# A group's finish placed between the turnings of the next group's outputs, with the maxima turned first

## The diff under test

A group's `finish` is no longer run at its own end. Its first tile stands ahead of the maxima in the next group's `turn_out`, its other tiles between the turnings of that group's outputs; then the projection of the group before follows, and only then the preparation. The maxima are turned before the outputs. The bank of `finish` and `project_out` is now 4. After the last group, `finish_all` and `project_out` run once more. ScalarE copies the maxima, then the tokens, then takes part in the preparation; VectorE adds the last group's result before the preparation. In the groups, `turn_out` is generated once for each possible number of tiles of the group before, and a branch on a register picks one.

```diff
 # TensorE, attend
-                        pe.wait_ge(x_added, groups + 1)
+                        pe.wait_ge(t_free, pe.snap(n_t) + 2)
...
                     if m == 0:
-                        pe.wait_ge(v4_full, groups + 1)
+                        pe.wait_ge(v4_full, begun + 1)
+                        wait_count(pe, x_added, n_g, 1)
...
+            def finish(q, tq, expert):
+                if expert:
+                    t = nc.tensor.matmul(bank[4][:, :], ON[:, q, :], GT[:, q, :], start=(q == 0), stop=(q == tq - 1))
+                else:
+                    t = nc.tensor.transpose(bank[4][:, q * P:(q + 1) * P], ON[:, q, :], ident[:, :])
+                if q == tq - 1:
+                    t.then_inc(u_full, 1)
+
+            def finish_ready(tq, expert):
+                pe.wait_ge(o_free, pe.snap(n_c) + 1)
+                pe.wait_ge(t_free, pe.snap(n_t) + 2)
+                wait_count(pe, x_added, n_g, 1)
+                if expert:
+                    pe.reg_add(n_e, n_e, tq)
+                    wait_count(pe, gt_built, n_e)
+
+            def turn_out(tq, last_tq, expert, next_maxima=True):
+                if last_tq:
+                    finish_ready(last_tq, expert)
+                    finish(0, last_tq, expert)
+                if next_maxima:
+                    wait_count(pe, s_free, n_s)
+                    wait_count(pe, m_free, n_m)
+                    turn_maxima()
                 pe.wait_ge(o_free, pe.snap(n_c) + 2)
-                wait_count(pe, u_kept, n_g, 1)
-                wait_count(pe, x_added, n_g, 1)
                 for q in range(tq):
+                    if 0 < q < last_tq:
+                        finish(q, last_tq, expert)
                     pe.reg_add(n_t, n_t, 1)
                     wait_count(pe, t_free, n_t)
...
 # TensorE, context
-                turn_out(TB)
-                if not last:
-                    wait_count(pe, m_free, n_m)
-                    turn_maxima()
+                if last:
+                    turn_out(TB, TB, False, False)
+                    project_out(0, False)
+                else:
+                    with pe.If(b > 0):
+                        turn_out(TB, TB, False)
+                    with pe.Else():
+                        turn_out(TB, 0, False)
+                    with pe.If(b > 0):
+                        project_out(0, False)
                     with pe.If(b < B - 3):
                         context_prepare()
-                finish(b, TB, False)
-                project_out(b, False)
...
             context(B - 1, True)
+            finish_all(TB, False)
+            project_out(0, False)
...
 # TensorE, group
-                turn_out(v)
-                wait_count(pe, m_free, n_m)
-                turn_maxima()
+                for w in range(v + 1):
+                    with pe.If(pe.snap(t_last) == w):
+                        turn_out(v, w, True)
+                with pe.If(this > 0):
+                    project_last()
                 with pe.If(this < NG - 3):
                     prepare_sized(group_at((this + 3) % NG), tiles((this + 3) % NG), v)
-                finish(this, v, True)
-                project_out(pe.snap(group_at(this) % E), True)
+                pe.reg_mov(t_last, v)
+                pe.reg_mov(e_last, pe.snap(group_at(this) % E))
...
+            for w in range(1, TB + 1):
+                with pe.If(pe.snap(t_last) == w):
+                    finish_all(w, True)
+            project_last()
...
 # ScalarE, group
                 attend(v, v)
                 keep_maxima()
+                with act.If(this > 0):
+                    keep_tokens()
                 with act.If(this < NG - 3):
                     expert_prepare((this + 3) % NG)
-                keep_tokens()
...
 # VectorE, group
                 normalise_out(v, dve.snap((this % 4) * 8 + TB))
+                with dve.If(this > 0):
+                    add_last()
+                dve.reg_mov(b_last, dve.snap(group_at(this) // E))
                 with dve.If(this < NG - 3):
                     expert_prepare((this + 3) % NG)
                 with dve.If(this < NG - 4):
                     one_hot((this + 4) % NG)
-                add_out(batch, gates[:, 3:4])
```

More of the change, by code:

```diff
@@ L776, in _ @@
             n_c = counter(pe, "n_c")
+            n_a = counter(pe, "n_a")
             n_t = counter(pe, "n_t")
@@ L815, in attend @@
                 before_m = pe.snap(n_m)
-                groups = pe.snap(n_g)
+                begun = pe.snap(n_a)
                 held = [None, None, None]
@@ L872, in attend @@
                     pe.wait_ge(m_free, before_m + (held[2][1] + 1))
+                pe.reg_add(n_a, n_a, 1)
                 pe.reg_add(n_s, n_s, n_pairs)
@@ L875, in attend @@
                 pe.reg_add(n_m, n_m, m_pairs)
-            def turn_out(tq):
+            def finish(q, tq, expert):
[20 more added lines that the diff above has]
+                    turn_maxima()
                 pe.wait_ge(o_free, pe.snap(n_c) + 2)
-                wait_count(pe, u_kept, n_g, 1)
-                wait_count(pe, x_added, n_g, 1)
                 for q in range(tq):
+                    if 0 < q < last_tq:
+                        finish(q, last_tq, expert)
                     pe.reg_add(n_t, n_t, 1)
@@ L929, in context_prepare @@
                 nc.tensor.matmul(bank[1][:, :], Wqk[:, 0, :], xT, start=True, stop=True).then_inc(q_full, 1)
[L931 to L943, removed]
             def project_out(e, expert):
@@ L949, in project_out @@
                     w = Wo[:, bass.ds(e, 1), :].rearrange("p e d -> p (e d)") if expert else cWo[:, :]
-                    t = nc.tensor.matmul(bank[7][:, i * D:(i + 1) * D], Usb[:, i * P:(i + 1) * P], w, start=True, stop=expert)
+                    t = nc.tensor.matmul(bank[4][:, i * D:(i + 1) * D], Usb[:, i * P:(i + 1) * P], w, start=True, stop=expert)
                     if not expert:
-                        t = nc.tensor.matmul(bank[7][:, i * D:(i + 1) * D], ones[0:1, :], cBo[:, :], start=False, stop=True)
+                        t = nc.tensor.matmul(bank[4][:, i * D:(i + 1) * D], ones[0:1, :], cBo[:, :], start=False, stop=True)
                 t.then_inc(y_full, 1)
@@ L973, in context, with finish_all @@
                 attend(b, TB, 2, None if last else (b + 1, TB, K, 2))
-                turn_out(TB)
-                if not last:
-                    wait_count(pe, m_free, n_m)
-                    turn_maxima()
+                if last:
[8 more added lines that the diff above has]
+                        project_out(0, False)
                     with pe.If(b < B - 3):
                         context_prepare()
-                finish(b, TB, False)
-                project_out(b, False)
+            def finish_all(tq, expert):
+                finish_ready(tq, expert)
+                for q in range(tq):
+                    finish(q, tq, expert)
             with pe.Fori(0, B - 1, 1) as b:
@@ L1099, in _, with project_last @@
             g = counter(pe, "g")
+            t_last = counter(pe, "t_last")
+            e_last = counter(pe, "e_last")
+            def project_last():
+                project_out(pe.snap(e_last, min_val=0, max_val=E - 1), True)
             def group(v, last):
@@ L1303, in keep_tokens @@
                 wait_count(act, u_full, a_u, 1)
-                nc.scalar.copy(Usb, bank[6][:, :]).then_inc(u_kept, 1)
+                nc.scalar.copy(Usb, bank[4][:, :]).then_inc(u_kept, 1)
             for b in range(2):
@@ L1313, in _ @@
                     keep_maxima()
+                with act.If(b > 0):
+                    keep_tokens()
                 with act.If(b < B - 3):
                     context_prepare()
-                keep_tokens()
+            keep_tokens()
             act.wait_ge(ln_var, 4)
@@ L1361, in group @@
                 attend(v, v)
+                this = act.snap(a_g, min_val=0, max_val=NG - 1)
                 keep_maxima()
-                this = act.snap(a_g, min_val=0, max_val=NG - 1)
+                with act.If(this > 0):
+                    keep_tokens()
                 with act.If(this < NG - 3):
                     expert_prepare((this + 3) % NG)
-                keep_tokens()
                 act.reg_add(a_g, a_g, 1)
@@ L1618, in add_out @@
                 xb = X2[:, bass.ds(dve.snap(b * S), S)]
-                nc.vector.scalar_tensor_tensor(out=xb, in0=bank[7][:, :], scalar=gate, in1=xb, op0=ALU.mult, op1=ALU.add)\
+                nc.vector.scalar_tensor_tensor(out=xb, in0=bank[4][:, :], scalar=gate, in1=xb, op0=ALU.mult, op1=ALU.add)\
                     .then_inc(x_added, 1)
@@ L1677, in context @@
                         feed_context((b + 3) % B)
-                add_out(b, gates[:, 1:2])
+                if last:
+                    add_out(b - 1, gates[:, 1:2])
+                else:
+                    with dve.If(b > 0):
+                        add_out((b + (B - 1)) % B, gates[:, 1:2])
```

(8 more changed lines are left out.)

## The program it belongs to

```python
x = x + tanh(g_xattn[0]) * attention(layernorm(x), ctx_768)
x = x + tanh(g_ffn[0])   * quantised_ffn(layernorm(x))
# third: 16 heads of 8 features against the context
q, k, v = x @ w_q + b_q, context @ w_k + b_k, context @ w_v + b_v
out = softmax(q k^T / sqrt(8)) v            # per batch and head
x = x + tanh(g_xattn[1]) * (out @ w_o + b_o)
# fourth: 4 experts, each attends among the tokens routed to it (top 2)
for e in range(4):
    order = argsort(~member, stable=True)    # the expert's tokens first
    xg = take(x, order)                      # x: the normalised input
    q, k, v = xg @ wq[e] + bq[e], xg @ wk[e] + bk[e], xg @ wv[e] + bv[e]
    att = softmax(where(valid, 0.5 * q k^T, -1e9))
    y = (att v) @ wo[e] + bo[e]
    out = out.at[bidx, order].add(wg[..., None] * y)
```

## The kernel as it stood

| | |
|---|---|
| median of three executions | 1190.42 us |
| the profiled execution | 1200.37 us |
| its span | 1198.7 us |
| TensorE matmul busy | 803.0 us (67%) |
| VectorE busy | 623.1 us (52%) |
| ScalarE busy | 458.3 us (38%) |
| GpSimd busy | 186.8 us (16%) |
| mean granted TensorE clock | 0.811 |
| chain that ended last | PE 47%, ACT 15%, issue 14%, DVE 11%, DMA 5% |

### Profiler output for the unedited kernel

One profiled execution on the slowest core, in us unless ns is written; L12 is line 12 of the kernel. 1 busy time (PEld: TensorE's weight loads), 2 busy tenths in 40 slices (PEclk: granted clock), 3 DMA queues, 4 the chain that ended last, 5 costly groups with the idle time before them and its releaser, 6 DMA issues.

```text
span 1198.7 us, 18243 instructions
## 1 busy us (share of the span) xinstructions
PE 803.0 (67%) x4531; PEld 388.8 (32%) x4567; DVE 623.1 (52%) x1133; ACT 458.3 (38%) x626; POOL 186.8 (16%) x223
## 2 busy tenths in 40 slices
PE   4675604436788743557737888758796878878775
PEld 2453204222333323444424444323323223232212
DVE  6325895353343236554345656547585764757501
ACT  1211751104455432122214444405351644636473
POOL 7000000100100010023222223303212204020200
PEclk9955856557898886556768889869997999999998
DMA  2000000244130100111332333314150502200001
GB/s 76 1 0 1 0 0 1 23 41 44 17 26 2 28 1 10 24 38 26 41 33 34 35 34 39 38 23 43 25 49 8 53 2 33 26 2 0 2 1 37
DMA packets 49509, 27.39 MB, mean 23 GB/s; under 512 B 16757, under 2 KB 49310, under 8 KB 49438
## 3 DMA queue, kind: packets, MB, share of 16 engines
q1 hardware_dynamic: 47989, 26.04, 17.8%
q10 hardware_dynamic: 1449, 0.40, 0.1%
HBM read 5.30 MB, written 1.05 MB: 5 GB/s over the span
## 4 chain that ended last, share of the span: by engine, by line
PE 47%; ACT 15%; issue 14%; DVE 11%; DMA 5%; SPq 4%; DVEq 3%; POOLq 1%; POOL 1%; ACTq 0%
PE bank L852 12%; ACT arena L1290 10%; PE bank L838 8%; PE bank L789 7%; DMA KS<-arena 3%; PE bank L938 3%; PE bank L1048 3%; PE bank L950 2%; PE bank L757 2%; SPq L400 2%; PE bank L886 2%; SPq L401 2%; DVE arena L1577 2%; DVE arena L1387 1%; DMA QS<-arena 1%
## 5 line engine op out<-in xcount | busy, mean ns | idle before, releaser
L1577 DVE TENSOR_REDUCE arena<-bank 128x2 f32<-128x1024 f32 (+4 forms) x290 | 310.2, 1085 | 123.7 <-PE bank L789 118.1
L1290 ACT ACTIVATE arena<-bank 128x1024 f32<-128x1024 f32 (+1 forms) x290 | 280.5, 990 | 200.3 <-PE bank L838 185.3
L789 PE MATMUL bank<-KS,QS 125*128 (+2 forms) x848 | 177.1, 315 | 70.5 <-ACT arena L1290 35.9
L838 PE MATMUL bank<-QS,KS 128*128 (+1 forms) x690 | 171.8, 345 | 21.1 <-DMA QS<-arena 10.1
L852 PE MATMUL bank<-arena 128*9 128x512 f32 (+3 forms) x1440 | 156.0, 512 | 29.9 <-ACT arena L1290 24.4
L789 PEld LDWEIGHTS bank<-KS,QS 125*128 (+1 forms) x848 | 82.3, 103 | 165.8 <-issue 125.4
L838 PEld LDWEIGHTS bank<-QS,KS 128*128 (+1 forms) x720 | 58.9, 99 | 158.4 <-issue 130.2
L886 PE MATMUL bank<-ident,arena 128*128 128x128 f32 x212 | 34.9, 307 | 50.3 <-issue 29.2
L1606 DVE RECIPROCAL arena<-bank 128x16 f32<-128x16 f32 x53 | 13.4, 252 | 106.1 <-PE bank L886 106.1
L539 POOL TENSOR_TENSOR arena<-arena 128x256 f32<-128x256 f32 (+1 forms) x27 | 24.9, 921 | 278.0 <-ACT arena L1256 278.0
L1048 PE MATMUL bank<-arena 128*128 128x128 bf16 (+3 forms) x188 | 44.6, 399 | 32.0 <-issue 32.0
(11 more groups left out here) (250 smaller groups left out, 972.8 us busy)
## 6 DMA issues: line engine op xcount, KB each, us to landing
QS<-arena SPq DMA_DIRECT2D x48, 128.0 KB
KS<-arena SPq DMA_DIRECT2D x24, 128.0 KB
QS<-arena SPq DMA_DIRECT2D x30, 64.0 KB
KS<-arena SPq DMA_DIRECT2D x30, 64.0 KB
QS<-arena SPq DMA_DIRECT2D x12, 96.0 KB
KS<-arena SPq DMA_DIRECT2D x12, 96.0 KB
Wraw<-in_L_ffn_wq_dram SPq DMA_DIRECT2D x17, 64.0 KB, 1.8
Wraw<-in_L_ffn_wk_dram SPq DMA_DIRECT2D x17, 64.0 KB, 1.9
```

What stands on the lines that cost most here:

```text
L789: t = nc.tensor.matmul(ring[max_slot(j)][:, b, jj * (512 // mh):jj * (512 // mh) + n], QS[0:MAXR, bass.ds(at + (h * HS + qt * P), P)], KS[ ...
L838: t = nc.tensor.matmul(ring[score_slot(x)][:, b, jj * N:(jj + 1) * N], KS[:, bass.ds(at + (h * HS + kt * P), P)], QS[:, bass.ds(at + h * H ...
L1290: nc.scalar.activation(to, ring[score_slot(x)][:, :, 0:hp * N], ACT.Exp).then_inc(s_free, 1)
L1577: nc.vector.tensor_reduce(mrun[:, at:at + 2 * mh].rearrange("p (b j) -> p b j", b=2), ring[max_slot(j)][:, :, :].rearrange("p b (j k) -> p ...
```

## A guess before measuring

TensorE carries group after group with boundaries of about 15 us, of which only its idle time can go. Terms 9 + 3 - 6 - 7 - 5 = -6 us gave 1184 us, range 1169 to 1201.

## Measured

The kernel now needs 1.0% more time.

| | before | after |
|---|---|---|
| median of seven executions | 1190.45 us | 1205.39 us |
| ratio to the kernel before | 1 | 1.0102, 95% interval 1.0066 to 1.0139 |
| the profiled execution, and its span | 1200.37, 1198.7 us | 1208.34, 1206.5 us |
| TensorE matmul busy | 803.0 us | 813.0 us |
| mean granted TensorE clock | 0.811 | 0.798 |

The change made the kernel 1.0% slower, about 12 us by the ratio; the forecast was 6 us less. A group's attention is cut at its first score and at its last value product or, where the next group is larger, at the row maxima of that group which follow it. The traced execution before lies 10 us above its median, the one after 3 us above, so the account explains a difference of 8 us and not of 12.

The account below looks back on a forecast made before the run.

Parts of the forecast that it names:

- My strongest way to the other side: Branches of the larger program: 1 us more idle time in each of sixteen groups beyond the sum, ending at 1200 us.
- More branches: +3 us: Whole program: the added branches cost 3 us; the term was stated without further derivation.
- 1.3 us gained on paper: Two-tile boundary: finish fills the 0.77 us wait for head outputs; the 0.83 us token wait shrinks to about 0.3.
- VectorE's one-hots make the first maximum 1.2 us late in eight groups, +9 us: Attention starts: one-hots follow the later preparation and delay maximum and attention, about 1.2 us in some eight groups, +9 us.
- the preparation start nearly 4 us later: Boundary: preparation for three groups on now follows finish (3.25 us), projection (1.15 us) and copy, less the hidden wait.
- The first group skips a finish that is done at the end, which cancels: First group and program end: the finish skipped first is done last, so the net effect is nil.
- In two groups the projection waits behind ScalarE's preparation, -6 us: Projections at 603 and 758 us: now placed before the wait (6.17 us in one), gaining 3 us each.
- Two groups that prepare nothing hide 3.5 us of their finish each, -7 us: Two groups before the last: finish of 5.41 us, put between turnings, hides about 3.5 us each, -7 us.
- The context boundaries, 1.7 us each, -5 us: Context boundaries: lose idle time such as the 0.68 us before their projection, about 1.7 us each, -5 us.

## Review

### Why the prediction was wrong

The change took the finish of a group from its own end and put it between the turnings of the next group's outputs. I forecast 1184 us from 1190, as a sum of -6 us; the measured ratio of 1.0102 is +12 us, and 1205.39 us lies above my range, which ended at 1201. My strongest way to the other side, more idle time at branches, ended at 1200 us. It named one of the causes, and with 16 us beyond the sum it gave more than the 9 us that the runs showed beyond my 3. Neither it nor the sum had the wait for GpSimd at the end.

The main cause is that three new costs (12, 10 and 7 us when each is removed alone, 21 us when all are removed) outweigh what the interleaving gains, about 9 us: the search for the right copy of the turnings, one-hots that run into the next attention, and a last GT (the matrix that places a group's tokens) that GpSimd can build only behind the last attention. Without all three the kernel measured 0.9926 of the time before.

- **"More branches: +3 us."** This term failed most. With two copies of the turnings in place of up to five the changed kernel fell from 1.0102 to 0.9999 of the time before, 12 us. In the traces of the two, 10.0 us of idle time ahead of the boundaries' first instruction are gone, 7.3 of them away from the changes of group size. No row stood behind my 3 us. In the old order the branches are mostly hidden behind the wait for ScalarE's copy of the head outputs, 0.77 us in the two-tile boundary. The new order had put `finish` first just because it needs an earlier copy and could use that wait; the branches took the very time that was to be filled (0.82 us idle with two tiles, 1.13 with four, against 0.33 and none with two copies). So my "1.3 us gained on paper" per boundary was about 0.5 us in the two-tile one. The Trainium skill (Advanced Engine Details and Errata, Control Flow Timing) gives about 108 ns for a compare-and-branch. Here a skipped copy costs more, 0.4 to 0.5 us each: against the kernel with two copies, where one more is skipped the gap differs by 0.49 us (two tiles) and 0.37 us (three tiles), and where three more are skipped by 1.12 to 1.34 us (four tiles).
- **VectorE's one-hots make the first maximum 1.2 us late in eight groups, +9 us.** The mechanism was right: with three quarters of the one-hots left out the changed kernel was 10 us faster and the kernel before not at all. That the sum agrees is in part luck. I had the preparation start nearly 4 us later; behind the two-tile attentions it starts after 5.5 to 7.0 us in place of 4.0 to 4.3, and the one-hots come late mainly because the next attention starts sooner (in one such boundary the one-hots start 1.1 us later and the attention 1.75 us sooner, both counted from the end of the attention before). The maximum was later than before by 0.0 to 1.1 us in the five groups with two tiles and by 1.4 to 2.5 us in the next three, and 6.8 of the 9.5 us that the attentions of that trace gave back lie in two groups. In the group with the latest maximum (53.40 us before, 57.27 after) the granted clock was 0.83 in the ten microseconds at the start, and 1.00 with the one-hots cut; but with two copies and all the one-hots it was 1.00 too, and the attention took 55.79 us. So about 2.4 us there are the pause, and the other 1.5 us go with the clock, whose fall no run ties to the pause.
- **"The first group skips a finish that is done at the end, which cancels."** It didn't. The first group's boundary gained 4.3 us (14.72 to 10.45), the stretch from the last value product to the end of the last projection lost 9.4 (13.01 to 22.38). Nothing is left at the end to cover the second finish, and I had not looked at what GpSimd waits for. It can't build the last GT until the finish before has read the buffer, so TensorE stood 4.88 us; the eight matmuls then took 6.27 us, against 5.29 before. With a buffer of its own for that GT the ratio fell to 1.0044, 7 us, and that stretch to 18.41 us.
- **In two groups the projection waits behind ScalarE's preparation, -6 us.** Their boundaries gained 1.3 us (16.66 to 15.37) and 0.2 us (19.45 to 19.22). The second projection did leave the wait, 0.35 us in place of 6.17, but behind it stood a DMA fill of the ring, for which ScalarE itself waited. That fill now ends 15.0 us after the attention, not 14.1, and the next attention waits 7.09 us behind it. I took the wait's owner, ScalarE, for its cause.
- **Two groups that prepare nothing hide 3.5 us of their finish each, -7 us.** I had read 5.41 us for both; the second finish took 3.71 us. Their boundaries gained 1.95 and 1.77 us. The attentions behind gave back 1.3 and 1.1 us, also with two copies. There GpSimd copies the next group's values only behind the four tiles of GT, 6.2 us of work, which now starts later, behind the finish in the boundary. The first value product came 4.47 and 3.62 us after the first score, where it had come 3.19 and 2.49 us after it. This is read from the timelines and was not tested by a run.
- **The context boundaries, 1.7 us each, -5 us.** Three of them gained 3.6, 3.4 and 3.3 us, twice what I had counted. From the last context attention to the first group's attention 8.6 us were lost: 5.8 ahead of the router, where a second finish and projection now stand, and the rest behind it, where the router's first 48 matmuls took 10.2 us at a granted clock of 0.50, against 7.2 us at 0.74 before. Net -1.7 us.
- **Not foreseen:** at the first change of group size TensorE jumps over copies of the attention that it doesn't need. That gap went from 15.97 to 7.42 us, a windfall that no part of the new order explains: the old order with only the branch copies added had it too (7.94 and 8.69 us in two traces). At the other two changes of size the gaps grew, from 9.46 to 10.19 and from 3.78 to 5.84 us, so 5.8 us are left of it. The Trainium skill (Runtime: NRT & Kernel Launch, Instruction fetch mechanics) says that a taken branch to a place outside the loaded window forces a fetch before execution goes on. The idle time put down to issue agrees with that; the instruction queue moved 44 packets before, 47 in the old order with copies and 49 after, and no run isolates a fetch.
- **Also not foreseen:** the preparation had finish and projection behind it, and they covered the wait for the values that VectorE adds. Now nothing covers it. TensorE stands 1.75 to 1.99 us ahead of eight attentions, 14.6 us in sum, and the boundaries gained what they did in spite of it. No run took this wait away.

### What to carry to other kernels

Before putting work into a wait, ask what else already hides in it: register work and branches are no rows of the busy time, and they take the place first. When work is moved past the end of its own stage, follow every single buffer that it frees to the engine that fills it next, and look at the last iteration, where nothing covers the wait. Moving a producer later is paid where its slowest follower ends, here VectorE's one-hots, not where the producer does. Finally, follow a wait to its last link: an engine that is late may itself wait for a DMA.

### What the runs showed of the hardware

The same piece of program ran at either level of TensorE's granted clock. In the first four microseconds of the same four-tile attention, TensorE's windows (us, matmul busy, granted clock, DMA share, GB/s) show in the changed kernel, behind a boundary with an idle 1.13 us in front of its finish:

```profile
1067.00:1071.00 4.00, 3.78 (x10) 0.57 0.00 0
```

and in the kernel before:

```profile
1069.00:1073.00 4.00, 3.48 (x19) 1.00 0.00 0
```

Nearly the same busy time is ten matmuls in one and nineteen in the other: a busy share says little without the clock beside it. These are the two levels, 1.2 and 2.4 GHz, mixed within the stretch. The Trainium skill (TensorE: Matmul & The Clock Gate, What's actually happening) says that the lower one is the default and that activity releases it. The rows agree in kind: behind the idle 7.42 us in the changed kernel the next two microseconds of matmuls ran at 0.50. Which shorter pause lets the clock fall they do not show. The kernel with a last GT of its own had the same idle 1.13 us in front of the same finish, and there the same start ran at full clock:

```profile
1064.50:1068.50 4.00, 3.06 (x12) 1.00 0.00 0
```

Nor does a low clock always cost time. This attention took 54.68 us in the changed kernel, at 0.57 in its first four microseconds, and 54.69 us with two copies of the turnings, at 1.00; in both, the first value product came only 4.5 us after the first score. The four-tile attention ahead of it took 55.13 us at 0.74 and 53.64 us at 1.00: there the level goes with 1.5 us.

A kernel's own executions spread more than the effects studied here: the kernel before took 1187.84 to 1206.95 us in 31 executions on one chip, and the two sets with the same edit of the old order (branch copies alone) gave 1.0076 and 1.0023. One of the ten executions with all three costs removed took 1836.28 us, against 1182.55 to 1194.59 for the others; it is not in the ratio, and its cause is open. Single effects below about 0.5% were read from the trace and the times together.
